# The first four adjacency tiles are requested after half of x instead of after all of x

## What was changed

GpSimd's wait ahead of its first sixteen requests (four tiles, four transfers each) names the semaphore of group 7 of x, where it named that of group 15. `NG` is 16. All else stays, the order of the instructions on every engine too.

```diff
-            pool.wait_ge(x_in[NG - 1], 16)
+            pool.wait_ge(x_in[NG // 2 - 1], 16)
             for i in range(RAW_TILES):
                 load_tile(i, i)
```

## What the kernel has to compute

```python
h = jnp.maximum(_layernorm(x, axis=-1), 0.0)      # x: (8192, 256) float32
H = h @ W_fc + b_fc
s_src = H @ w_att[:256]
s_dst = H @ w_att[256:]
scores = s_src[:, None] + s_dst[None, :] + b_att
scores = jnp.where(A > 0, scores, -1e9)           # A = adj
alpha = jax.nn.softmax(scores, axis=1)
out = x + alpha @ H
```

## The kernel as it stood

| what | value |
|---|---|
| time, median of 3 runs | 1007.78 us (1007.41 to 1008.14) |
| the profiled execution, time | 1007.17 us |
| its span in the profile | 1005.4 us |
| TensorE matmuls, busy | 975.9 us (97%) |
| VectorE, busy | 733.8 us (73%) |
| ScalarE, busy | 87.5 us (9%) |
| GpSimd, busy | 139.6 us (14%) |
| chain that ended last | TensorE 93%, VectorE 5%, issue 1%, ScalarE 1%, DMA 1% |
| granted TensorE clock, mean | 0.997 |

### Profiler output for the unedited kernel

One profiled execution on the slowest core, in us unless ns is written; L12 is line 12 of the kernel. 1 busy time (PEld: TensorE's weight loads), 2 busy tenths in 40 slices (PEclk: granted clock), 3 DMA queues, 4 the chain that ended last, 5 costly groups with the idle time before them and its releaser, 6 DMA issues.

```text
span 1005.4 us, 22164 instructions
## 1 busy us (share of the span) xinstructions
PE 975.9 (97%) x8587; PEld 868.2 (86%) x8587; DVE 733.8 (73%) x1367; ACT 87.5 (9%) x213; POOL 139.6 (14%) x262
## 2 busy tenths in 40 slices
PE   3998999999999999999999999999999999999997
PEld 2886888888888888888888888888888888888886
DVE  5995999987777876778777786767777777767611
ACT  3776800000000000000000000000000000000000
POOL 0310022121111111110111101111011111100000
PEclk9999999999999999999999999999999999999999
DMA  9997489999888898888888898888988889860000
GB/s 306 205 213 153 92 158 220 224 221 200 162 163 163 174 179 155 169 163 179 175 159 165 163 183 169 161 163 166 185 162 164 161 172 183 161 129 16 21 10 12
DMA packets 64486, 160.34 MB, mean 159 GB/s; under 512 B 6608, under 2 KB 31568, under 8 KB 64464
## 3 DMA queue, kind: packets, MB, share of 16 engines
q0 software_dynamic: 36864, 134.23, 69.8%
q1 hardware_dynamic: 26896, 25.18, 8.3%
q10 hardware_dynamic: 704, 0.66, 0.3%
HBM read 285.87 MB, written 8.39 MB: 293 GB/s over the span
## 4 chain that ended last, share of the span: by engine, by line
PE 93%; DVE 5%; issue 1%; ACT 1%; DMA 1%; ACTq 0%; SPq 0%; DVEq 0%
PE acc L400 45%; PE acc L397 44%; PE acc L360 3%; DVE stats L580 1%; PE turn_acc L352 1%; DVE turned L688 1%; DVE late L628 1%; DMA g_mem<-x 1%; DVE mask L683 0%; DVE g_mem L760 0%; DVE mean_var L583 0%; ACT late L479 0%; DVE rstd L590 0%; ACT L474 0%; ACT g_mem L490 0%
## 5 line engine op out<-in xcount | busy, mean ns | idle before, releaser
L400 PE MATMUL acc<-g_mem,turned 128*128 128x258 f16 x4096 | 895.6, 273 | 1.5 <-DVE g_mem L760 1.5
L397 PE MATMUL acc<-g_mem,turned 128*128 128x256 f16 x4096 | 895.5, 273 | 1.5 <-DVE g_mem L760 1.5
L400 PEld LDWEIGHTS acc<-g_mem,turned 128*128 128x128 fp8e4 x4096 | 401.4, 98 | 50.9 <-DVE g_mem L756 1.9
L397 PEld LDWEIGHTS acc<-g_mem,turned 128*128 128x128 fp8e4 x4096 | 401.6, 98 | 49.0 <-DVE g_mem L760 1.7
L683 DVE TENSOR_SCALAR mask<-raw 128x2048 fp8e4<-128x2048 bf16 x256 | 294.9, 1213 | 0.0
L688 DVE STREAM_TRANSPOSE turned<-mask 128x512 int32<-128x512 int32 x256 | 246.5, 1020 | 0.0
L246 POOL DMA_DIRECT2D raw<-adj x256 | 138.9, 544 | 745.9 <-DVE mask L683 671.6
L768 DVE COPY e_sums<-acc 128x2 f32<-128x2 f32 x64 | 10.1, 158 | 232.7 <-PE acc L400 232.7
L360 PE MATMUL acc<-w_ext,y_t 128*128 128x258 f32 x256 | 59.2, 385 | 0.0
L360 PEld LDWEIGHTS acc<-w_ext,y_t 128*128 128x128 f32 x256 | 48.2, 193 | 6.7
L352 PE MATMUL turn_acc<-ident,late 128*128 128x128 f32 x128 | 18.5, 293 | 18.6 <-ACT late L479 15.8
(11 more groups left out here) (61 smaller groups left out, 97.1 us busy)
## 6 DMA issues: line engine op xcount, KB each, us to landing
raw<-adj POOLq DMA_DIRECT2D x256, 512.0 KB, 9.2
late<-x SPq DMA_DIRECT2D x64, 128.0 KB, 7.6
out<-late SPq DMA_DIRECT2D x64, 128.0 KB, 6.9
g_mem<-x SPq DMA_DIRECT2D x15, 512.0 KB, 8.7
g_mem<-x SPq DMA_DIRECT2D x2, 256.0 KB, 4.7
w_ext<-L_gnn_W_fc ACTq DMA_DIRECT2D x1, 256.0 KB, 4.4
wa_b<-L_gnn_w_att ACTq DMA_DIRECT2D x1, 256.0 KB, 5.2
b_all<-L_gnn_b_fc ACTq DMA_DIRECT2D x1, 128.0 KB, 6.7
```

Of the source, the lines that this page charges most:

```text
L397: return nc.tensor.matmul(acc[:, bank, 0:D], turned_t, low[:, t], start=False, stop=False)
L400: return nc.tensor.matmul(acc[:, bank, 0:D + 2], turned_t, high_e[:, t], start=(t == 0), stop=(t == NT - 1))
```

## Timing with the edit

Run time went up by 0.7%.

The change made the kernel slower: 1014.56 us (median of 6 runs, 1013.94 to 1015.12) against 1007.69 us (6 runs, 1006.56 to 1008.14), a ratio of 1.007 with a 95% interval of 1.0059 to 1.0081, or 6.9 us. The span of the profiled execution went from 1005.4 to 1012.3 us.

What follows compares the result with a forecast made beforehand. The prediction took the first stage as bound by the chain through VectorE, ScalarE and TensorE. Nothing saved and a wait of some 17 us for group 12, taken as 16 us, on 1007.8 us gave 1024 us, range 1007 to 1033.

Steps and rivals of the forecast that it cites:

- there was nothing to gain: VectorE's masks at 49.96 and 67.20 us start without idle time, so requests some 14 us earlier save nothing.
- the queues take turns by packet: On each DMA engine x gets 1 KB per 0.355 us beside the adjacency, 46 GB/s in all.
- sharing by time: DMA engines: x keeps half its rate, last group near 45 us, time stays 1007.8 us; within 0.2% got 22%.
- The time a group takes: A 512 KB group of x beside the adjacency takes 11.4 us instead of 1.7 us.
- When the sharing begins: Group 7 lands near 16.5 us, adjacency flows from about 18.5 us; groups 9 to 15 of x share the engines.
- they add little: Groups 13 to 15 of x: the sixteen transfers are through by about 70 us, then x finishes quickly.
- the rest of the sum: VectorE waits some 17 us for group 12's statistics, taken as 16 us, giving 1024 us.
- the delay goes to the end in full: After the first stage TensorE is busy nearly throughout, so a first-stage delay, taken as 16 us, reaches the end whole.

## Review

### Why the direction was right and the size more than twice too large

The main cause: while both queues have work, the DMA engines send one packet of x (1 KB) for one packet of the adjacency (3.7 KB on average), so x falls from 350 to 370 packets per us to 49, and the last two of its 16 groups come after VectorE wants them. VectorE waited 0.93 us for group 14 and 6.35 us for group 15, and the kernel lost 6.9 us. The prediction had this mechanism and put the loss at 16 us.

- **That there was nothing to gain: right.** The prediction found no wait for the adjacency on VectorE. After the change the first mask started at 50.00 us against 49.96, and with the request moved after group 11 of x, still 5.7 us early but clear of x, the kernel took 1007.89 us against 1007.58.
- **That the queues take turns by packet: right, and shown.** Between 32 and 60 us they sent 1374 and 1373 packets, and in a third of a us each starts 13 to 16, about one for each of the 16 engines. The way that the prediction saw to no loss, sharing by time, is out: the adjacency's packets took 88.8% of the engines' time and those of x 17.3%. With x's last four groups read in packets of 512 B, the count stayed one to one (841 and 843 in 16 us), x moved half as much, and the kernel took 1021.46 us. The Trainium skill, "DMA: Bandwidth & Descriptors", section "Queues, rings and completion order", says that a DMA engine goes round the queues that have work and changes between them only where a packet ends, and that a packet is typically some 9 to 17 descriptors. The counts agree with the turns; how many of the page's descriptors make one of the profile's packets no run here shows.
- **The time a group takes: nearly right.** The prediction said 11.4 us for a group of x beside the adjacency. Groups 14 and 15 were taken up at 60.19 and 71.15 us, each as soon as it landed: 11.0 us apart. In part two errors offset each other: a turn took 0.33 us (28 us of 16 engines over 1374 packets) and not 0.355, but a group is in only with the last of its sixteen completion signals, where the prediction reckoned with the average.
- **When the sharing begins: the step that failed.** The prediction had the adjacency flow from 18.5 us, with groups 9 to 15 of x still to come, so that group 12 would be 17 us late. The request went out at 18.8 us instead of 16.5, because group 7 landed later than the average rate said, and the adjacency's first packets left only after 23 us, 4.3 us behind the request, where 2 had been allowed; so the sharing began at 23.1 us and not at 18.5. In those 4 us x ran on at its full rate and sent three more groups: from 24 us to the end of x its queue had 2082 packets left, which at 528 a group (512 and 16 more) is 3.9. Only groups 12 to 15 were slowed; 12 and 13 came in time, and the waits fell on 14 and 15, of which the prediction had said that they add little.
- **The last group landed later than its average rate says: not in the prediction.** At 49 packets in each us the 2082 would have been through near 66 us; the last left at 70.4 us. The sixteen completion signals of group 15, read here as one from each DMA engine, came between 62.3 and 71.1 us, where in the kernel before they came between 28.9 and 30.2. An estimate from these numbers: an engine that is 1.3 us behind at the full rate is seven times as far behind at a seventh of it, about 9 us. No run tested this.
- **That the rest of the sum came out** was shown by bringing that start to where the prediction had put it: with the request after group 4 of x, the first adjacency packets left between 18.5 and 19 us, VectorE waited 1.62, 8.16 and 8.31 us for groups 10 to 12, and the kernel took 1025.87 us, where the prediction had said 1024. The prediction was a sound sum for a request 4.4 us earlier than the real one.
- **That the delay goes to the end in full: right.** VectorE took up group 15 at 71.15 us instead of 63.64, 7.5 us late; the reduction after the first stage was 7.6 us late, and the last tile 7.65 us (the last store came out 0.7 us shorter in this execution, which leaves the 6.9). TensorE's mean granted clock was 0.70 between 75 and 80 us, so that it ran partly at the lower of its two levels, after 5 us in which it did nothing, but the delay grew by only about 0.1 us there.
- **The loss has a threshold.** With three tiles early and the fourth after all of x, the kernel took 1007.74 us: x was in at 60.89 us, and VectorE came to its last group at 64.35. Asking for the fourth tile early makes the whole difference between no loss and 6.9 us.

### What to carry to other kernels

When two queues share the DMA engines, compare their packet sizes, not their bytes: here 1 KB against 3.7 KB left the small-packet stream about a seventh of its rate. Then work out which of its transfers is still under way when the other queue's first packet leaves (not when it is requested), and compare each landing, on the slowest DMA engine, with the moment that the data are wanted. Here the loss was nil up to that deadline and grew fast behind it: a request 5.7 us early cost nothing, 11.7 us early 6.9 us, and 16.1 us early 18.3 us. An early request is worth something only where the trace shows a wait for what it brings.

### What the hardware showed that was not expected

GpSimd's requests took far longer to reach the engines while x was flowing. Counted in half-microsecond windows, the first adjacency packet left 1.0 to 1.5 us after the request in the kernel before, when x was through, but 4.2 to 4.7 us after it in the change (18.79 us, then 23.0 to 23.5), 4.1 to 4.6 with the request after group 4, 3.9 to 4.4 with three tiles early, and 3.2 to 3.7 with the request after group 11. What holds the first packets back was not tested and stays open.

The turns were also stricter than a sum on averages needs: over 28 us of sharing the counts of the two queues differed by one packet. They did not bring a group in all at once: the first and the last of the sixteen completion signals of group 15 were 1.3 us apart in the kernel before, and 8.8 us after the change.
